# Gather products over existing node blocks, gathered pairs one chunk later, early fold

### Which function is being tuned?

```python
x = layernorm(x + log_softmax(gin2(relu(gin1(x)))))
# relational layer
W_rel = (w_comp @ V).reshape(90, 16, 16)
e = concat([x[src] @ Ws.T, edge_attr @ Ws.T, x[dst] @ Ws.T]) @ Wa.T     # one number per edge
msg = einsum('ei,eio->eo', x[src], W_rel[edge_type]) * e
out = layernorm(x + segment_sum(msg, dst))
```

### What was edited?

The gather products of classes 1 to 3 cover 6 node blocks instead of 7 (25 blocks over 4 classes). In each chunk the pairs gathered by DMA are now worked on in the next chunk (`gathered_pairs`), and the order of the fills follows. ScalarE computes the one-hot of the last class as relu(1 - |digit - lane|). The softmax adds x before the logarithm is there, and the logit copies come after it. The edge attributes of the last, short block (37 tiles) are loaded in 32 and 5 rows. 20 of the 25 node blocks are folded, added, normed and stored ahead of the last 5. Some small operations that build the tables are merged, and the digits of chunks 0 and 1 are loaded earlier.

```diff
-FILLS = ((7, 9), (9, 11), (11, 13), (0, 2), (2, 4), (4, 6), (6, 7))
+FILLS = ((0, 2), (2, 4), (4, 6), (6, 7), (7, 9), (9, 11), (11, 13))
+DVE_CLASSES = KC - 1
+EARLY = DENSE[4][1]
...
# ScalarE
-            act.wait_ge(s_lT, 1)
-            nc.scalar.copy(logit[:, 0:512], PS[0][:, :]).then_inc(s_logit, 1)
-            nc.scalar.copy(logit[:, 512:], PS[1][:, 0:EDGE_COLS - 512]).then_inc(s_logit, 1)
             act.wait_ge(s_sm, 1)
             nc.scalar.activation(tB, tA, ACT.Exp).then_inc(s_exp, 1)
             act.wait_ge(s_sum, 1)
             nc.scalar.activation(st2[:, :], st1[:, :], ACT.Ln).then_inc(s_ln, 1)
+            act.wait_ge(s_lT, 1)
+            nc.scalar.copy(logit[:, 0:512], PS[0][:, :]).then_inc(s_logit, 1)
+            nc.scalar.copy(logit[:, 512:], PS[1][:, 0:EDGE_COLS - 512]).then_inc(s_logit, 1)
...
+            def source_distance(n, k):
+                act.wait_ge(s_bc[k], 8 * (n - k + 2))
...
+                nc.scalar.activation(distance, spread_dig[:, k, :], ACT.Abs, bias=lane[:, KC + L:KC + L + 1]
+                                     ).then_inc(s_dist, 1)
+            def last_class(n, k):
...
+                nc.scalar.activation(src_oh[:, k, KC - 1, :], distance, ACT.Relu, scale=-1.0,
+                                     bias=lane[:, KC + L + 1:]).then_inc(s_ohA, 1)
...
+                    if staged and i == 0:
+                        source_distance(n + 1, 1 - k)
+                    if staged and i == 1:
+                        last_class(n + 1, 1 - k)
...
# VectorE
                 for w in range(QW):
                     mask(w)
-                    if w == 0:
-                        dve.wait_ge(s_r3[k], 8 * DT * (n - k + 2))
...
-                        scale("dma", by_dma, landed)
+                    if before and w == 0:
+                        gathered_pairs(n - 1, 1 - k, 0)
                     pick_x(w)
...
+                    if before and w in range(4):
+                        gathered_pairs(n - 1, 1 - k, w + 1)
...
-            dve.wait_ge(s_sT, 1)
-            chain(v.tensor_tensor(tA, by_node, x2N, ALU.add))
-            layer_norm(tA, tA, 2).then_inc(s_res, 1)
+            for h, (a, b) in enumerate(((0, EARLY), (EARLY, NC))):
+                dve.wait_ge(s_sT, h + 1)
+                chain(v.tensor_tensor(tA[:, a:b, :], by_node[h], x2N[:, a:b, :], ALU.add))
+                layer_norm(tA[:, a:b, :], tA[:, a:b, :], 2 + h, a, b).then_inc(s_res, 1)
...
# TensorE
+                    o = PS[b][:, q * FX * HC:(q + 1) * FX * HC].rearrange("p (f h) -> p f h", h=HC)
                     for i in range(KC * 3):
-                        last = mm(PS[b][:, q * FX * HC:(q + 1) * FX * HC], src_oh[:, k, i // 3, t * P:(t + 1) * P],
-                                  x2_parts[:, i // 3, i % 3].rearrange("p f h -> p (f h)"),
-                                  start=(i == 0), stop=(i == KC * 3 - 1))
+                        c, part = divmod(i, 3)
+                        h = len(range(c, NC, KC))
+                        last = mm(o[:, :, 0:h], src_oh[:, k, c, t * P:(t + 1) * P], x2_parts[:, c, part, :, 0:h],
+                                  start=(i == 0), stop=(i == KC * 3 - 1), skip_group_check=True)
...
+                pe.wait_ge(s_mask, WCHUNKS * QW)
+                pe.wait_ge(s_c3, EARLY_CHUNKS * CW + 1)
+                fold_nodes(0, 0, EARLY)
                 gather_and_sum(WCHUNKS, 1, here=False, ahead=False)
                 sum_chunk(WCHUNKS - 1, 0)
                 pe.wait_ge(s_c3, WINDOWS + 1)
...
+                fold_nodes(1, EARLY, NC)
...
# attribute loads
+    for t0, t1 in ((0, tiles),) if tiles == P else ((0, tiles // 16 * 16), (tiles // 16 * 16, tiles)):
+        yield (attr[top + t0 * P:top + t1 * P, :].rearrange("(t e) f -> t (e f)", e=P)[
+            :, q * ATTR_E * F:(q + 1) * ATTR_E * F], sb[t0:t1, :])
```

More of the change, by code:

```diff
@@ L81 @@
 AFTER = tuple(min(GROUPS - 1, -(-b * P * 13 // 200) + 4) if b < NC else GROUPS - 1 for _, b in DENSE)
+EARLY = DENSE[4][1]
+EARLY_CHUNKS = -(-GA * (AFTER[4] + 1) // (CW * G))
+assert EARLY_CHUNKS < WCHUNKS - 1
 assert TILES_A >= TILES and ACHUNKS % 2 == 1 and WA * NC <= 512
@@ L165, in build_gnn @@
         u_part = sb("u_part", [KS, 4], BF16)
-        lane = sb("lane", [P, KC + L])
+        lane = sb("lane", [P, KC + L + 2])
         fold_cols = sb("fold_cols", [P, F])
@@ L357, in build_gnn @@
         s_exp = sem("exp_done")
+        s_xz = sem("x_added")
         s_sum = sem("exp_sum")
@@ L382, in build_gnn @@
         s_ohT = sem("source_one_hots_ready")
+        s_dist = sem("source_distance")
+        s_ohA = sem("last_source_class_ready")
+        s_d3 = sem("gathered_pairs_step")
         s_st3 = sem("chunk_staged")
@@ L420, in build_gnn @@
         s_keys = sem("keys_staged")
-        s_prev = sem("prev_keys_ready")
         s_oh = sem("window_operands_ready")
@@ L507, in _, with load_weights @@
             load_attr(range(RING, ATTR_N))
-            sp.wait_ge(s_sm, 1)
-            sp.dma_start(w_out[:, :, 0:F], w_tab.rearrange("(r i) o -> r i o", i=F)).then_inc(s_wr, 16)
+            def load_weights():
+                sp.dma_start(w_out[:, :, 0:F], w_tab.rearrange("(r i) o -> r i o", i=F)).then_inc(s_wr, 16)
             def spread_digits(n, k):
@@ L534, in _ @@
             with sp.If(even > 0):
+                sp.wait_ge(s_den, 2 * ND)
                 spread_digits(0, 0)
                 spread_digits(1, 1)
+                load_weights()
                 sp.wait_ge(s_ab, 1)
@@ L548, in _ @@
             with sp.Else():
+                sp.wait_ge(s_sm, 1)
+                load_weights()
                 sp.wait_ge(s_split_t, 4)
@@ L572, in _ @@
             top = (NC - 1) * P
-            sp.dma_start(out[0:top, :].rearrange("(c p) f -> p c f", p=P), tA[:, 0:NC - 1, :]).then_inc(s_out, 16)
+            sp.dma_start(out[0:EARLY * P, :].rearrange("(c p) f -> p c f", p=P), tA[:, 0:EARLY, :]).then_inc(s_out, 16)
+            sp.wait_ge(s_res, 2)
+            sp.dma_start(out[EARLY * P:top, :].rearrange("(c p) f -> p c f", p=P), tA[:, EARLY:NC - 1, :]).then_inc(s_out, 16)
             sp.dma_start(out[top:NODES, :], tA[0:NODES - top, NC - 1, :]).then_inc(s_out, 16)
-            sp.wait_ge(s_out, 32)
+            sp.wait_ge(s_out, 48)
         @block.gpsimd
@@ L623, in gather_window_rows @@
                 if n >= 2:
-                    pool.wait_ge(s_outer, 2 * n - 3)
+                    pool.wait_ge(s_outer, 2 * n - 2)
                 for j in range(DT):
@@ L826, in copy_types @@
                 act.copy(type_f[:, k, :, :], type_bf).then_inc(s_typec, 1)
+            def source_distance(n, k):
+                act.wait_ge(s_bc[k], 8 * (n - k + 2))
+                if not isinstance(n, int) or n >= 1:
+                    act.wait_ge(s_ohA, n)
+                nc.scalar.activation(distance, spread_dig[:, k, :], ACT.Abs, bias=lane[:, KC + L:KC + L + 1]
+                                     ).then_inc(s_dist, 1)
+            def last_class(n, k):
+                if not isinstance(n, int) or n >= 2:
+                    act.wait_ge(s_g, (n - 1) * QW)
+                act.wait_ge(s_dist, n + 1)
+                nc.scalar.activation(src_oh[:, k, KC - 1, :], distance, ACT.Relu, scale=-1.0,
+                                     bias=lane[:, KC + L + 1:]).then_inc(s_ohA, 1)
             def copy_fill(n, k, i):
@@ L852, in copy_sum, with root_of_early @@
                 nc.scalar.copy(sums[:, bass.ds(at + 1, W - 1)], o[:, 1:W]).then_inc(s_c3, 1)
+            def root_of_early():
+                act.wait_ge(s_var, 2)
+                nc.scalar.activation(st2[:, 0:EARLY], st1[:, 0:EARLY], ACT.Sqrt).then_inc(s_sqrt, 1)
             def chunk_copies(n, k, staged=True, typed=True, filled=True, summed=True):
-                if staged:
-                    stage_chunk(n + 1, 1 - k)
                 if typed:
@@ L867, in chunk_copies @@
                             copy_sum(n - 2, j, at[j])
+                    if staged and i == 0:
+                        source_distance(n + 1, 1 - k)
+                    if staged and i == 1:
+                        last_class(n + 1, 1 - k)
+                    if staged and i == 3:
+                        stage_chunk(n + 1, 1 - k)
             with act.If(even > 0):
+                source_distance(0, 0)
+                last_class(0, 0)
                 act.wait_ge(s_bT, 1)
@@ L879, in _ @@
                 chunk_copies(WCHUNKS, 1, staged=False, typed=False)
+                root_of_early()
                 chunk_copies(WCHUNKS + 1, 0, staged=False, typed=False, filled=False)
@@ L884, in _ @@
                 stages(2, src_row)
+                root_of_early()
             act.end_ifs()
-            act.wait_ge(s_var, 2)
-            nc.scalar.activation(st2[:, :], st1[:, :], ACT.Sqrt).then_inc(s_sqrt, 1)
+            act.wait_ge(s_var, 3)
+            nc.scalar.activation(st2[:, EARLY:], st1[:, EARLY:], ACT.Sqrt).then_inc(s_sqrt, 1)
         @block.vector
@@ L1172, in gin, with layer_norm @@
```

(139 more changed lines are left out.)

30 lines of the change are left out of this document (10 added, 20 removed).

### What does the profiler show before the change?

The page is one execution under the profiler, slowest core; times in us unless marked ns, Lnnn a source line. Parts: engine busy times, 40 slices in busy tenths (PEclk is TensorE's granted clock), DMA queues, the critical chain, the costliest instruction groups (busy, mean ns, idle before and its releaser), DMA issues.

```text
span 903.8 us, 27636 instructions
## 1 busy us (share of the span) xinstructions
PE 740.8 (82%) x9597; PEld 648.0 (72%) x9597; DVE 735.3 (81%) x1419; ACT 441.5 (49%) x1490; POOL 398.1 (44%) x380
## 2 busy tenths in 40 slices
PE   2457677677786037999999999999999999999964
PEld 2344445444432037999999999999999999999954
DVE  3898989999768819888898898898898899899711
ACT  2265666766622201355555455555555555555550
POOL 1300000000000177777767776777777777777000
PEclk9599999999988569999999999999999999999985
DMA  4000000000034211121111121121121121121000
GB/s 95 15 1 1 1 2 1 1 1 1 15 134 149 57 24 19 36 53 31 35 47 31 34 50 31 30 53 30 32 52 31 33 51 31 31 53 31 6 2 10
DMA packets 91981, 30.23 MB, mean 33 GB/s; under 512 B 77428, under 2 KB 86221, under 8 KB 91928
## 3 DMA queue, kind: packets, MB, share of 16 engines
q1 hardware_dynamic: 77744, 25.79, 11.0%
q0 software_dynamic: 11904, 3.26, 3.2%
q10 hardware_dynamic: 2280, 0.52, 0.3%
HBM read 28.76 MB, written 0.75 MB: 33 GB/s over the span
## 4 chain that ended last, share of the span: by engine, by line
PE 65%; DVE 20%; issue 5%; DMA 4%; ACT 2%; ACTq 1%; POOL 1%; DVEq 0%; SPq 0%; POOLq 0%
PE ps L1692 30%; PE ps L1712 22%; DVE window L1044 9%; PE ps L1526 4%; PE ps L1722 4%; DVE window L1050 4%; DMA window<-in_edge_attr 2%; PE ps L1555 2%; POOL arena L627 1%; DVE window L1080 1%; DMA arena<-x_tab,src_row 1%; DVE window L1083 1%; PE ps L1758 1%; ACT arena L852 0%; DVE window L1059 0%
## 5 line engine op out<-in xcount | busy, mean ns | idle before, releaser
L627 POOL DMA_INDIRECT arena<-x_tab,src_row x372 | 388.0, 1043 | 417.2 <-DMA x_tab<-arena 281.0
L1692 PE MATMUL ps<-arena 128*128 128x119 bf16 x5208 | 322.9, 218 | 26.9 <-DVE arena L1375 17.8
L1692 PEld LDWEIGHTS ps<-arena 128*128 128x128 bf16 x5208 | 306.3, 99 | 35.7 <-DVE arena L1375 18.3
L1712 PE MATMUL ps<-arena 128*90 128x128 f32 (+1 forms) x1612 | 239.3, 291 | 0.0
L834 ACT COPY arena<-ps 90x384 f32<-90x384 f32 (+1 forms) x217 | 98.2, 453 | 218.4 <-PE ps L1712 209.8
L1712 PEld LDWEIGHTS ps<-arena 128*90 128x90 f32 x1612 | 191.6, 159 | 7.6 <-issue 7.6
L1526 PE MATMUL ps<-window 128*128 128x300 bf16 (+2 forms) x812 | 116.4, 288 | 61.3 <-DVE window L1050 61.1
L728 ACT CAST arena<-ps 128x500 f32 x203 | 121.5, 598 | 78.0 <-PE ps L1529 58.3
L1403 DVE TENSOR_TENSOR arena<-arena,ps 128x768 f32<-128x768 f32 (+1 forms) x124 | 136.7, 1122 | 1.1
L1044 DVE TENSOR_TENSOR window<-iota_hi,doubled 128x800 bf16<-128x800 f16 (+1 forms) x232 | 131.9, 632 | 0.3 <-PE ps L1529 0.3
L1526 PEld LDWEIGHTS ps<-window 128*128 128x128 bf16 x812 | 64.9, 101 | 92.2 <-DVE window L1050 71.7
(11 more groups left out here) (180 smaller groups left out, 402.3 us busy)
## 6 DMA issues: line engine op xcount, KB each, us to landing
arena<-rem_tab SPq DMA_DIRECT2D x31, 448.0 KB
arena<-b_tab SPq DMA_DIRECT2D x403, 6.0 KB
window<-in_edge_attr SPq DMA_DIRECT2D x12, 512.0 KB, 4.2
arena<-x_tab,src_row POOLq DMA_INDIRECT x372
arena<-in_dst SPq DMA_DIRECT2D x1, 384.0 KB
arena<-in_src SPq DMA_DIRECT2D x1, 384.0 KB
arena<-in_edge_type SPq DMA_DIRECT2D x1, 384.0 KB
arena<-const_check ACTq DMA_DIRECT2D x1, 320.0 KB, 4.1
```

The costliest lines, as they stand in the source:

```text
L627: pool.indirect_dma_start(x_rows[:, k, j, :], None, x2_tab, bass.IndirectOffsetOnAxis(ap=src_row[:, t:t + 1], axis=0),).then_inc(s_r3[k], 16)
L1692: last = mm(PS[b][:, q * FX * HC:(q + 1) * FX * HC], src_oh[:, k, i // 3, t * P:(t + 1) * P], x2_parts[:, i // 3, i % 3].rearrange("p f h ...
L1712: last = mm(PS[FILL_BANK[i]][0:RELS, at + d0 * F:at + d1 * F], type_f[:, k, G * j + q, :], outer[q][:, k, j, :], start=(q == 0), stop=(q = ...
```

### How fast was the old version?

| what | value |
|---|---|
| median of 3 runs | 906.38 us |
| profiled execution: its own time | 905.66 us |
| its span in the profile | 903.8 us |
| TensorE busy, share of the span | 740.8 us, 82% |
| VectorE busy | 735.3 us, 81% |
| ScalarE busy | 441.5 us, 49% |
| GpSimd busy | 398.1 us, 44% |
| chain that ended last: gather products (L1692), fills (L1712) | 30%, 22% |
| mean granted clock of TensorE | 0.935 |

### What happened to the run time?

Change in run time: -1.0%.

The change takes 896.99 us (median of 4 runs, 895.19 to 900.84) against 906.8 us before in the same comparison: a ratio of 0.9899, 95% interval 0.9871 to 0.9927, so about 10 us faster. The prediction was 851 us, and the range of 836 to 873 us does not hold the time. The profiled execution after took 898.38 us, its span is 896.6 us.

What follows compares the result with a forecast made beforehand. The prediction took TensorE to bound the long stage (busy all 384 us from 416 to 800 us). Gains of 24 (products), 15, 3, 5 (start) and 9 us (end) summed to 56 us, giving 851 us, range 836 to 873 us.

Steps and rivals of the forecast that it cites:

- a gain of 24: Long stage: 27 us from narrower gather products, counted as 24 us since the last class may sometimes come late to TensorE.
- Fewer columns, 27 us: Gather products: three of four classes lose 17 columns, about 7 ns in 126 products of each of 31 chunks: 27 us.
- The strongest way to the other side: Narrowed products: gapped runs of six cost 20 ns each, TensorE loses 78 us, time near 930; slower by over 0.2%: 0.03.
- The last class may come late to TensorE now and then: Long stage: ScalarE takes two passes, has room on average, but may sometimes delay TensorE; 24 us counted instead of 27.
- one chunk of VectorE's work (15): Start: the gathered rows' landing holds up chunk 1 instead of chunk 0, so one chunk of VectorE's work leaves the path: 15 us.
- the softmax (3): Start: the reordered softmax lets the work there begin about 3 us earlier.
- the edge attributes (5): Start: the 11.42 us wait for edge attributes shrinks where 37 rows are split in 32 and 5: 5 us.
- The end, 9 us: End: four fifths of the 10.72 us fold and the norm behind it move ahead: 9 us, after slightly delaying the last fills.

### Why was the prediction wrong?

**What made the measured time.** From one cast of the type one-hots to the next, once a chunk, the time divides so: the start, to chunk 2, gained 23.8 us and the end 7.3, but the 28 chunks between lost 24.0 us, where a gain of 24 was forecast. The main cause of the loss is that the load of the source digits, from which the one-hots of the gather products are made, comes late: with that load alone issued earlier the kernel took 875.45 us for 896.99, the chunk went from 17.99 back to 17.07 us (17.13 before), and TensorE was busy all of 416 to 800 us again. The main cause of the missing gain is that the narrowed products have gaps between their runs of 6 columns: with the digits early and the same columns laid out without gaps it took 849.81 us. That this is nearly the 851 us of the forecast is in part luck: a product without gaps saves some 9 ns (0.16 us / 18) where 7 were forecast, and about a quarter of what the products save did not reach the kernel's time.

**Fewer columns, 27 us: the step that failed in the products.** The forecast reasoned that the load of 128 columns of weights does not set the pace, so a product of 102 columns saves 7 ns. The first half holds: a run of 24 products, 18 of them with 64 columns, took 0.86 us behind the same loads. The second put the gaps at nothing in the sum. A run of 24 took 1.31 us before and after, 1.30 with gaps and 1.15 without in one kernel. The gaps cost 8 ns a product (0.15 us / 18), what the 17 columns save, and with early digits and all products 119 columns wide again the kernel took 874.14 us, for 875.45 with the narrow ones.

The Trainium skill has this on its page "PSUM — Partial Sum Buffer", under "Specifications (TRN2)": access patterns that are not contiguous slow matmuls significantly. The traces agree for gaps in the written place alone, 1.34 for 1.15 us a run; gaps in the operand that is read, alone, cost somewhat less, 1.27 us.

**The strongest way to the other side: right in kind, over-sized.** It named the gaps, at 20 ns a product and 930 us in all. They cost 8 ns, which cancels the gain and adds nothing; the price stood with the rival and not in the sum.

**"The last class may come late to TensorE now and then", at 3 us of 27: the step that failed in the middle.** From 416 to 800 us TensorE waited for it 10 times, up to 2.2 us at a time, which makes most of its 12 us of idle time there. The forecast looked at how busy ScalarE was (207 of 384 us), and not at what its first pass waits for. The chain of waits of the change shows one turn (SPq is the engine that issues the loads):

```profile
621.97 1.15 DVE arena L1427
...
623.23 2.67 SPq L531
...
626.06 0.33 SPq L536
...
632.63 10.91 DMA arena<-rem_tab
```

and in the next stretch, the second pass and the products that waited for it:

```profile
646.31 1.80 ACT arena L856
...
648.37 1.48 PE ps L1751 x24
```

L1427 is the outer product of the pairs gathered by DMA, now done in the middle of the next chunk. It frees a buffer of destination logits; the issuing queue then reads 13 places (2.67 us), issues 13 small loads (6.3 us), and only then the digits, which land 10.91 us later. ScalarE makes its first pass, works off copies, makes the second, and 25 us after the buffer came free TensorE may begin the gather products of the chunk after the next. In the timeline of VectorE, the last outer product before such a release and the first `mask` of the chunk (VectorE's first work on its gather products), before the change:

```profile
604.04 2.32 DVE L1403 TENSOR_TENSOR arena<-arena,ps 128x896 f32<-128x896 f32 x2
...
608.18 0.41 DVE L1375 TENSOR_TENSOR arena<-ps,arena 128x238 f32<-128x238 f32 x1
```

and after it, in the other order:

```profile
617.57 0.41 DVE L1459 TENSOR_TENSOR arena<-ps,arena 128x238 f32<-128x238 f32 x1
...
621.97 1.14 DVE L1427 TENSOR_TENSOR arena<-arena,ps 128x960 f32<-128x960 f32 x1
```

So before, the buffer came free at the end of a chunk's VectorE work, about 1.9 us ahead of the next chunk's first `mask`; after, 5.5 us behind it. The late pairs moved a release by 7 us, and the release lay in front of a load that has no part in the pairs. This is read from the trace; no run moved the pairs back alone. With the last class back on VectorE, and the digits still behind the small loads, the chunk took 17.40 us (chunks 2 to 30) and the kernel 881.21 us. Late digits alone cost about 0.3 us a chunk, ScalarE's two passes behind them another 0.6; with early digits TensorE had no idle time left by them from 416 to 800 us.

**The start, one chunk of VectorE's work (15), the softmax (3) and the edge attributes (5): right.** 23.8 us by the cast of chunk 2. The store that opens the gathers came 7.6 us earlier (300.69 for 308.31 us): the last edge attributes were reduced at 291.3 us for 296.3, without the wait of 11.42 us, and the rest is the softmax. The remaining 16 us go with the pairs one chunk later; no run tested these shares one by one. The page "DMA: Bandwidth & Descriptors" of the Trainium skill, "Why a DMA increments its semaphore by 16 and not by 1", says that a load is spread over the largest number of engines up to 16 that divides its outer size, which is one engine for 37 rows and 16 for 32. The vanished wait fits that, and so do two stretches of some 4 us before the change (from 264 and 271 us) in which the DMA moved 14 to 28 GB/s, for up to 342 between them; no run here changed this load alone.

**The end, 9 us: right, a little large.** 7.3 us. From the start of the last fold to the end of the span it took 20.0 us before and 7.4 after, 12.6 us gained; but the early fold of 4.64 us sits in front of the last sums, and these came 5.2 us later after the cast of the last chunk, where the forecast allowed for a little. The early fold is short because the clock was high: 40 products took 116 ns each at a mean granted clock of 0.93 (862 to 866.6 us), the last 10 took 219 ns each at 0.50, the lower level of 1.2 GHz, as the 50 did before (214 ns at 0.50). The clock fell right behind the early fold (0.50 from 866.6 to 869 us), though TensorE was busy without a break.

### What carries over to other kernels?

Before you count columns that a matrix product saves, look at whether those that stay lie in one piece, for the operand that is read and for the place that is written; if not, change the layout first. When work is moved to a later step, list what its end releases, and what stands behind that release in the same queue: the load that came late here had nothing to do with the work that moved. An engine with half its time free can still be late: ask when its input comes, not only how long it works. And a price that you give a rival belongs in the sum too, until a row shows that it is nothing.

### What did the runs show of the hardware?

- Gaps between runs of 6 columns cost a product of 102 columns some 8 ns, and the costs of the two sides do not add up (24 products, 18 of them so: 1.27 us with gaps in what is read, 1.34 in what is written, 1.30 in both, 1.15 in neither).
- Fewer columns of weights made products slower: with 64 instead of 128 columns of weights in 18 of 24, a run took 1.74 us for 1.31 at 119 moving columns, and 1.32 us for 0.86 at 64. That is some 25 ns more for each of the 18. The page "TensorE: Matmul & The Clock Gate" of the Trainium skill, "Weight-path perf modes — Fast Weight Load (FWL) and DoubleRow", says that the fast load is on only for 128 columns of a type that is not FP32; the two times agree with that.
- The digits, 448 KB, landed 10.91 us after their issue behind 13 small loads of the same queue. How long they take alone was not measured.
